# Requesting the first-layer weights of the last four experts from another engine, later

## What was changed

The requests of the two `w1b` loads leave ScalarE's queue, where they stood after the last matrix was made, and stand in SyncE's queue behind the requests of `w1a`, which themselves stand behind the last row loads and the wait for the last applied set. The separate wait for the last matrix goes with them. Nothing else is changed.

```diff
@@ SyncE, spectral_apply
                     load_rows(sp, dram, ys, HALVES - 1, CHUNKS, rows_in)
                     sp.wait_ge(applied, SETS)
                     load_experts(sp, dram, w1a, w1_in, range(W1_PARTS[0] // W1_STEP))
+                    load_experts(sp, dram, w1b, w1_in, range(W1_PARTS[0] // W1_STEP, W1_LOADS), W1_PARTS[0] // W1_STEP)
@@ take, which ScalarE runs with mine = 0
                 if odd and mine == 0:
                     results(i, 2)
-                if mine == 0 and s == SETS - 2:
-                    eng.wait_ge(g_made, SETS * NQ)
-                    load_experts(eng, dram, w1b, w1_in, range(W1_PARTS[0] // W1_STEP, W1_LOADS), W1_PARTS[0] // W1_STEP)
```

## The computation

```python
x = x + _L0_conv_ref(_ln_c(x), L0_conv_W)             # minus the L1 distance of 3x3 patches
t = t + _L0_ffn_ref(_ln_t(t), ...)                    # spectral filters over the 784 pixels
x = x + _L1_conv_ref(_ln_c(x), L1_conv_weights, L1_conv_bias)
...
logits = jnp.einsum('bsd,ed->bse', x, gate_w) + gate_b
probs = jax.nn.softmax(logits, axis=1)
vals, idx = jax.lax.top_k(probs.transpose(0, 2, 1), K)          # K = 8 pixels for each expert
pooled = jnp.einsum('bked,bke->bed', gathered, topv)
h = jax.nn.gelu(jnp.einsum('ebd,edh->ebh', h, weight1), approximate=False)   # 64 x 129 x 512
out = jnp.einsum('ebh,eho->ebo', h, weight2)                                # 64 x 513 x 128
outputs = outputs.at[jnp.arange(Bn)[:, None], flat_idx].add(weighted)
```

## The kernel as it stood

| what | value |
|---|---|
| time, median of 3 runs | 1129.21 us (1127.19 to 1130.79) |
| time of the profiled execution | 1128.64 us |
| span of the slowest core (core 2) | 1126.7 us |
| spans of the eight cores | 1120.9 to 1126.7 us |
| mean granted TensorE clock, the eight cores | 0.980 to 0.987 |
| result stores `scratch_yt<-k_yc`, 960 to 984 us, request to landing | 2.1 us (median) |
| first product of the experts starts | 1080.96 us |
| wait for the last second-layer weights (chain of waits, from 1088.09 us) | 23.21 us |
| second-layer products of the last step start | 1111.44 us |

### Profiler output for the unedited kernel

One profiled execution on the slowest core, in us unless ns is written; L12 is line 12 of the kernel. 1 busy time (PEld: TensorE's weight loads), 2 busy tenths in 40 slices (PEclk: granted clock), 3 DMA queues, 4 the chain that ended last, 5 costly groups with the idle time before them and its releaser, 6 DMA issues. The chain is left out here.

```text
span 1125.8 us, 27902 instructions; the slowest of 8 cores (1120.9 to 1126.7 us)
## 1 busy us (share of the span) xinstructions
PE 1077.6 (96%) x12601; PEld 604.4 (54%) x12601; DVE 894.3 (79%) x1077; ACT 863.5 (77%) x805; POOL 9.4 (1%) x112
## 2 busy tenths in 40 slices
PE   6999989999999999999999999989999999989896
PEld 4554547554554554545564446555566666645542
DVE  6999999999999999999999999944666666603311
ACT  5999999999999999999999999932565655500210
POOL 2000000000000000000000000000000000000010
PEclk8999999999999999999999999989999999989998
DMA  7000000300001200000400000651942161279675
GB/s 175 2 23 24 2 1 31 99 2 2 1 2 47 59 2 2 1 2 2 104 2 1 2 2 1 153 142 66 225 121 70 55 178 47 59 279 327 226 242 172
DMA packets 34477, 83.14 MB, mean 74 GB/s; under 512 B 16212, under 2 KB 20662, under 8 KB 32342
## 3 DMA queue, kind: packets, MB, share of 16 engines
q1 hardware_dynamic: 33656, 76.75, 23.9%
q10 hardware_dynamic: 704, 4.61, 1.2%
HBM read 70.68 MB, written 10.67 MB: 72 GB/s over the span
## 5 line engine op out<-in xcount | busy, mean ns | idle before, releaser
L719 PE MATMUL a_acc<-a_diff,a_selectors 128*32 128x378 f32 (+3 forms) x8704 | 697.5, 480 | 15.4 <-ACT a_diff L490 9.5
L719 PEld LDWEIGHTS a_acc<-a_diff,a_selectors 128*32 128x32 f32 x8704 | 371.9, 110 | 338.9 <-issue 205.0
L490 ACT ACTIVATE a_diff<-s_fp,a_neg 128x1512 f32<-128x1512 f32 (+2 forms) x388 | 550.4, 2435 | 4.1 <-PE a_acc L719 4.0
L625 DVE TENSOR_SCALAR a_diff<-a_z,a_w 128x1458 f32<-128x1458 f32 (+2 forms) x532 | 493.8, 995 | 9.0 <-PE a_acc L719 8.2
L1090 DVE COPY bm_gf<-g_gp 128x480 f32<-128x480 f32 (+3 forms) x220 | 125.1, 613 | 65.0 <-PE g_gp L1023 65.0
L1120 ACT ACTIVATE bm_gf<-g_gp 128x480 f32<-128x480 f32 (+1 forms) x220 | 112.0, 562 | 82.6 <-PE g_gp L1023 82.6
L490 ACT ACTIVATE a_diff<-a_z,a_neg 128x1512 f32<-128x1512 f32 (+2 forms) x104 | 150.5, 1535 | 6.0 <-DVE a_z L306 4.2
L637 DVE SCALAR_TENSOR_TENSOR a_diff<-a_z,a_w,a_diff 128x1512 f32<-128x1512 f32 x64 | 114.6, 1790 | 0.7
L1023 PEld LDWEIGHTS g_gp<-k_hats,k_mat 128*128 128x128 bf16 x1280 | 84.6, 98 | 42.6 <-DVE bm_gf L1090 21.8
L1050 PE MATMUL bm_yp<-bm_gf,k_tab 128*32 128x256 f32 x1568 | 106.4, 385 | 0.9 <-issue 0.9
L1023 PE MATMUL g_gp<-k_hats,k_mat 128*128 128x160 bf16 (+1 forms) x1280 | 104.7, 232 | 1.7 <-PEq L737 1.5
(11 more groups left out here) (223 smaller groups left out, 409.3 us busy)
## 6 DMA issues: line engine op xcount, KB each, us to landing
k_w1a<-in_w SPq DMA_DIRECT2D x10, 2048.0 KB, 18.8
a_cand<-in_mat SPq DMA_DIRECT2D x4, 2048.0 KB, 15.3
k_mat<-scratch_mat_parts SPq DMA_DIRECT2D x32, 256.0 KB, 10.4
k_tab<-scratch_utab SPq DMA_DIRECT2D x6, 960.0 KB, 5.3
k_w1b<-in_w ACTq DMA_DIRECT2D x2, 2048.0 KB, 11.5
k_w2a<-in_w SPq DMA_DIRECT2D x2, 2048.0 KB, 34.4
scratch_utab<-k_tab SPq DMA_DIRECT2D x4, 960.0 KB, 7.0
scratch_mat_parts<-a_mpart SPq DMA_DIRECT2D x4, 768.0 KB, 5.4
```

The lines of the kernel that those rows point to most:

```text
L490: act.activation(placed(n, g, t), image(t, source), ACT.Relu, bias=neg[:, t.j, t.tap, g:g + 1]).then_inc(act_tile, 1)
L625: dve.tensor_scalar(placed(n, g, t), image(t), scalar, None, ALU.max).then_inc(dve_tile, 1)
L719: mm = pe.matmul(to, selectors[:, t.j * PER_GROUP:(t.j + 1) * PER_GROUP], at, start=(n == 0), stop=(n == STEPS - 1), skip_group_check=True)
```

## On the chip

The kernel now needs 0.68% less time.

The changed kernel takes 1121.71 us (median of five runs, 1120.21 to 1122.84), against 1129.21 us for the kernel before (1127.19 to 1132.1). The ratio is 0.9932, with a 95% interval from 0.9914 to 0.9951: 7.7 us less, or 5.5 to 9.7 us by the interval. Runs in which a die of the chip was held at a lower clock took 1158 us and more; they are in none of the ratios and medians here.

A forecast was written before the change was run, and what follows sets the result against it. The prediction took a chain of small transfers, delayed by the early w1b loads, to bound the kernel where the change acts. Idle time of 5 us plus 2.6 us of slow products, about 7.5 us, gave 1121.7 us, range 1118.5 to 1126.5 us.

The forecast's parts named there:

- What bounds the kernel there: Before the last inverse products: small transfers behind early w1b loads; stores take 9.6 us, and should land about 7 us earlier.
- ScalarE's requests themselves: ScalarE's two w1b requests at the old moment, 0.87 us, were claimed not to be on the path.
- The idle time: TensorE's 5.42 us wait for the last rows: about 5 us removed, with rows there at about 1006.
- The clock: Last 16 inverse products, 8.03 us at granted clock 0.66: up to 2.6 us saved, perhaps 1 us in the norm behind.
- The bytes that come behind: 4.2 MB behind w1a just fit the DMA idle time; 23.1 MB move until about 1073, experts start at 1073 to 1075.
- The strongest way to a slower kernel: Longer weight stream runs into last second-layer loads; end near 1133 us at 300 GB/s; slower by over 0.3%: chance 0.04.
- Passed on to the end: From the experts to the end: all of the about 7.5 us won earlier reaches the kernel's time.
- The sum: Whole kernel: 5 us of idle time plus 2.6 us of slow products, about 7.5 us, giving 1121.7 us.

## Afterwards

### Why the prediction was right

**What bounds the kernel there.** The prediction said that the two early w1b loads, 4.2 MB, keep the DMA engines busy when the last result stores are asked for, so that the last rows come late and TensorE waits. That is the main cause of the measured outcome, and it is shown. With w1b behind the rows, the stores land after 1.9 to 2.0 us on all cores instead of 8.0 to 10.4 us, and the kernel takes 1121.71 us instead of 1129.21 us (ratio 0.9932). With w1b requested by SyncE but at the old moment, the stores took 7.4 to 9.9 us and the ratio was 0.9992. With w1b requested by ScalarE as before but after the last rows had landed, they took 1.9 us and the ratio was 0.9945. With one of the two loads at the old moment they took 2.5 to 4.0 us, and the ratio was 0.9947. So it is the moment and the bytes, not the engine or the queue. That ScalarE's requests themselves (0.87 us) were not on the path holds too.

A separate queue did not protect the stores: with w1b on ScalarE's queue and the stores on SyncE's, they waited as long as with both on one queue. The Trainium skill, in DMA: Bandwidth & Descriptors, section "Queues, rings and completion order", says that each DMA engine takes turns between queues packet by packet. The trace agrees where both queues are seen at work. On core 2 before, ScalarE's queue moved 1.66 MB in 117 packets from 998 to 1002 us, and SyncE's queue 0.03 MB in 109, so about one for one, of some 14 KB and some 0.3 KB on average. From 1002 to 1003.6 us, as w1b came to its end, SyncE's queue moved 467 packets, and the stores landed 9.6 us after their request. That from 993.3 to 998 us SyncE's queue moved no packet at all, beside 105 of the other, is more than turns explain, and stays open.

**The idle time.** Forecast to shrink by about 5 us, since rows asked for near 998 us would be there before TensorE needs them. On the core that the forecast was read from, it fell from 5.42 to 0.30 us; on average over the eight cores from 4.76 to 0.30 us, so by 4.5 us. The cores had waited between 2.84 and 6.84 us, and a forecast from the slowest one was a little too large for the mean.

**The clock.** Forecast: up to 2.6 us from the last 16 inverse products, and perhaps 1 us behind them. Measured: 7.92 to 5.72 us, so 2.2 us, and 0.8 us behind them. The 2.6 us rested on 5.4 us for these products at full clock, by the pace of the first 40; they take 5.70 us. Before, the granted clock of core 2 from 1010 to 1015 us was 0.50 of full speed, 1.2 of 2.4 GHz, right after the 5.42 us in which TensorE did nothing:

```profile
1010.00:1015.00 5.00, 2.89 (x5) 1.66 (x6) 0.00 (x0) 0.00 (x0) 0.00 (x0) 0.50 0.99 331
```

After, it stays at 1.00 there on this core, and on four of the eight it falls once in the norm. The Trainium skill, in TensorE: Matmul & The Clock Gate, Part 1, gives the clock gate these two states, the lower one for an idle engine; the traces of the kernel before and of the changed one agree. An experiment confirms the cause: with small products filling the gap of the kernel before, everything else in the program left as it was, those 16 products took 5.84 us. (That trace also had stretches at 0.81 of full speed, a third level.) The step from there to the end is not shown by itself: the filled kernel came to the experts only 1.8 us earlier, as its first 40 inverse products ran at the 0.81 and took 15.0 us instead of 13.4 us, and its time did not go down (ratio 1.0008). The clock term is real as part of the 7.4 us that the change wins before the experts, but it can't be counted as microseconds of the kernel's time on its own.

**The bytes that come behind.** Forecast: the stream of 23.1 MB ends about 1073 us, the experts start at 1073 to 1075 us, so w1b fits into the hole (the stretch ahead of the experts in which the DMA engines stood idle) and costs nothing. Measured: on core 2 the stream ended at 1067.50, and the experts started at 1067.21. Both moments are earlier than forecast, mostly because this core came to its first inverse product at 989.3 in this execution and at 993.3 before. Counted from there, the forecast for the experts is 80 to 82 us, and measured were 77.9 us on core 2 and 79.4 us on average. The stream took 71.4 us from its first request, where 71 us were forecast. With w1b left out altogether the ratio was 0.9944, not below that of the changed kernel. The strongest way to a slower kernel, that the longer stream runs into the last second-layer weights, did not come about. Its price, an end near 1133 us at 300 GB/s, does not follow from the forecast's own terms either: 23.1 MB from 1002 would end at 1079 and the last 10.5 MB 35 us later, at 1114 (an estimate), while before the last of them landed at 1116.6. What the forecast had not seen is how near the limit is: from the landing of the last early load to the request of the first late one only 1.7 us are left on core 2, and 1.7 to 5.0 us on the eight cores, 3.4 us on average, where there were 14.5 us before.

**Passed on to the end.** The forecast was that all of it is. The stretch from the experts to the end took 47.4 us before and 47.7 us after. When TensorE in the changed kernel was made to reach the experts 6.9 us later, with the weight stream as early as ever, the gain was lost (ratio 0.9998), so it is the earlier start of the experts that counts. That all of it is passed on is less sure than that: with w1b requested by ScalarE after the rows, with half of it early and with none of it the experts came about as early (79.4 to 80.1 us after the first inverse product, against 86.8 us before), but the stretch behind them took 49.0 to 49.2 us and the ratios were 0.9944 to 0.9947, so 6.0 to 6.3 us.

**The sum.** About 7.5 us and 1121.7 us were forecast, and 1121.71 us measured. Part of that closeness is luck. The idle time and the last products were each put 0.4 to 0.5 us too high, and the 0.8 us behind them, which the forecast named as perhaps 1 us, were left out of its sum and made up for it. The interval of the ratio alone is 4 us wide.

### What to carry to other kernels

Before a large load is started "because its buffer is free", look for the small dependent transfers that will be asked for while it is in flight: a few MB in front of a 32 KB store cost that store 7 us here, and neither another engine nor another queue helps. If the load isn't needed soon, ask for it behind them, after checking that there is a hole in the DMA engines' work later that takes its bytes. A TensorE wait of a few microseconds costs more than itself, as the products behind it ran at half the clock for a while (7.92 us instead of 5.72 us here, after 4.8 us of waiting). Filling the gap with idle work kept them fast but won no time here; such work can also hold TensorE beyond the moment at which the rows are there.

### What the runs showed that was not expected

The stretch from the experts to the end is bound by the 10.5 MB of second-layer weights, and it took 45.7 to 49.7 us from core to core in the kernel before, the shorter times on the cores that came last. The windows of two neighbouring cores of before show why that may be; the moments are counted from each core's own start, and the rows fit together if the cores started at about the same time. First core 3, which starts its experts at 1074.1 us:

```profile
1080.00:1083.00 3.00, 3.00 (x32) 1.10 (x28) 0.69 (x1) 0.63 (x1) 0.00 (x0) 1.00 1.02 437
1092.00:1095.00 3.00, 3.00 (x28) 1.23 (x28) 0.69 (x1) 0.60 (x1) 0.00 (x0) 1.00 1.02 317
```

and then core 2, which starts them at 1081.0 us:

```profile
1080.00:1083.00 3.00, 2.25 (x22) 0.89 (x25) 0.41 (x2) 1.28 (x1) 1.41 (x6) 1.00 0.00 0
1092.00:1095.00 3.00, 3.00 (x30) 0.94 (x32) 0.00 (x0) 0.60 (x1) 0.00 (x0) 1.00 1.04 333
1107.00:1110.00 3.00, 2.39 (x23) 1.10 (x12) 0.69 (x1) 0.00 (x0) 0.00 (x0) 1.00 0.94 403
```

The last number is GB/s. Core 3 moves 437 GB/s while core 2 moves nothing, both move 317 and 333 GB/s together, and core 2 gets 403 GB/s when core 3 is nearly done. The Trainium skill, in HBM Reference, Specifications (TRN2), says that two cores share the bandwidth of one memory domain and that a core alone gets more than half of it, about 425 GB/s; these rows agree, though which cores are a pair was not tested. So a core that comes late gets part of its delay back, and one that comes early loses some of its lead. The kernels whose cores wait unevenly for their rows (before, and w1b by SyncE at the old moment) have the shortest last stretches, 47.4 and 46.7 us; all the others but the changed kernel itself have 48.5 to 49.2 us. That this is the reason was not tested by a run of its own.
